# Who issues the first weight chunks, and where the second x part is split, in a one-core fused adaLN + FFN kernel

**Trace summary.** The page is one execution under the profiler, slowest core; times in us unless marked ns, Lnnn a source line. Parts: engine busy times, 40 slices in busy tenths (PEclk is TensorE's granted clock), DMA queues, the critical chain, the costliest instruction groups (busy, mean ns, idle before and its releaser), DMA issues.

```text
span 70.1 us, 1147 instructions
## 1 busy us (share of the span) xinstructions
PE 66.7 (95%) x414; PEld 65.3 (93%) x414; DVE 58.6 (84%) x135; ACT 29.5 (42%) x54; POOL 22.4 (32%) x21
## 2 busy tenths in 40 slices
PE   5999999999999999999999999999999999999950
PEld 5999999999999999999999999999999999788940
DVE  1069999996799999999999996998999987789760
ACT  0633466309990839989995400083300102300000
POOL 4000000799999993000000000000000005999700
PEclk9999999999999999999999999999999999999999
DMA  0799999976000000000000000000000000009974
GB/s 0 188 386 421 415 422 389 431 264 252 4 0 0 0 0 0 0 9 0 5 0 0 0 0 0 0 0 0 0 0 9 0 0 0 5 0 376 372 275 174
DMA packets 3989, 7.71 MB, mean 110 GB/s; under 512 B 528, under 2 KB 1808, under 8 KB 3984
## 3 DMA queue, kind: packets, MB, share of 16 engines
q1 hardware_dynamic: 3696, 7.31, 27.1%
q10 hardware_dynamic: 288, 0.33, 1.5%
HBM read 5.54 MB, written 2.10 MB: 109 GB/s over the span
## 4 chain that ended last, share of the span: by engine, by line
PE 95%; DVE 1%; issue 0%
PE ps L782 43%; PE ps L718 26%; PE ps L811 18%; PE ps L695 4%; PE ps L806 2%; PE ps L698 1%; DVE x_f L689 1%
## 5 line engine op out<-in xcount | busy, mean ns | idle before, releaser
L284 POOL TENSOR_TENSOR b_lo<-b_f,b_hi 128x512 fp32r<-128x512 f32 x1 | 1.3, 1286 | 31.7 <-DVE turn_f L575 31.7
L782 PE MATMUL ps<-t_hi,wm_hi 128*128 128x392 f32 x24 | 8.3, 345 | 0.0
L782 PE MATMUL ps<-t_lo,wm_hi 128*128 128x392 f32 x24 | 8.2, 341 | 0.0
L782 PE MATMUL ps<-t_hi,wm_lo 128*128 128x392 f32 x24 | 8.2, 341 | 0.0
L718 PE MATMUL ps<-wm_hi 128*128 128x256 f32 (+1 forms) x32 | 6.5, 327 | 0.0
L718 PE MATMUL ps<-wm_lo,wm_hi 128*128 128x256 f32 (+1 forms) x32 | 6.3, 320 | 0.0
L274 POOL TENSOR_TENSOR wm_f<-x_f 128x512 f32<-128x512 f32 x2 | 2.6, 1308 | 11.1 <-DMA x_f<-xt 11.1
L718 PE MATMUL ps<-wm_hi,wm_lo 128*128 128x256 f32 (+1 forms) x32 | 6.1, 312 | 0.0
L676 DVE TENSOR_TENSOR x_f<-ps,x_f 128x512 f32<-128x512 f32 x7 | 4.7, 690 | 1.2 <-PE ps L811 1.1
L718 PEld LDWEIGHTS ps<-wm_hi,wm_lo 128*128 128x128 f32 x32 | 5.5, 196 | 0.0
L782 PE MATMUL ps<-r_hi,x_hi 128*128 128x392 f32 x16 | 5.5, 341 | 0.0
(11 more groups left out here) (112 smaller groups left out, 184.9 us busy)
## 6 DMA issues: line engine op xcount, KB each, us to landing
x_f<-xt SPq DMA_DIRECT2D x4, 512.0 KB, 9.3
out<-x_f SPq DMA_DIRECT2D x7, 256.0 KB, 2.1
wm_f<-wm SPq DMA_DIRECT2D x3, 580.0 KB, 5.8
c_f<-ar SPq DMA_DIRECT2D x1, 272.0 KB, 8.6
wm_f<-s SPq DMA_DIRECT2D x2, 128.0 KB, 3.3
turn_f<-s_late SPq DMA_DIRECT2D x1, 256.0 KB, 6.9
bias_all<-bias SPq DMA_DIRECT2D x1, 256.0 KB, 10.4
b_f<-b SPq DMA_DIRECT2D x1, 256.0 KB, 10.0
```

The costliest lines, as they stand in the source:

```text
L284: nc.gpsimd.tensor_tensor(b2_lo[:, :], b2_f[:, :], b2_hi[:, :].bitcast(F32), ALU.subtract).then_inc(b2_lo_done, 1)
L782: mm = nc.tensor.matmul(ps[:, bank, 0:SIDE], left(low_x, t, c), right(low_r, c), start=(clears and c == 0 and n == 0), stop=(c == 1 and n ...
```

**Starting point.**

| what | value |
|---|---|
| median time | 71.74 us |
| profiled execution, its own time | 71.94 us |
| its span | 70.1 us |
| TensorE matmul busy | 66.7 us (95%) |
| VectorE, ScalarE, GpSimd busy | 58.6, 29.5, 22.4 us |
| chain that ended last | TensorE 95%, VectorE 1% |
| granted TensorE clock, 2 us stretches up to 36 us | 1.00 in each |
| DMA from 4 to 14 us | 399 to 425 GB/s in each stretch of 2 us |
| chunk one: its split starts, its first matmul | 6.54 us, 8.44 us |
| chunk two: its split starts, its first matmul | 7.98 us, 11.98 us |
| second product phase that needs the first sum of x: first operand parts ready | 28.93 us, the phase about 31 us |

**Computes.**

```python
h1   = x @ W.T + 2 * lora(x, A1, B1, top2_softmax(x @ Wr1.T + 5 * one_hot(ids)))
out  = x + h1 @ W2.T + b2 + 2 * lora(h1, A2, B2, top2_softmax(h1 @ Wr2.T))
# lora(x, A, B, g) = sum over the 8 experts e of g[e] * (x @ A[e].T) @ B[e].T, with rank 16
```

**Change tried.** Chunk one's transfer (k = 1) moves from SyncE's queue to ScalarE's, behind the two m pieces of chunk zero and ahead of ScalarE's first cast. SyncE waits until the first s piece has landed before it issues chunk two, chunk three and all behind them. The high part of x part one (group 1) is cast after ScalarE's last folded copy, not before the first; its low part is subtracted after the two sums that read the folded blocks' right halves, not before them.

```diff
@@ block.sync
             for h, (a, b) in enumerate(s0_cols):
                 sp.dma_start(wm_f[:, 0, a:b], s0[:, a:b]).then_inc(s0_in[h], 16)
-            for k in range(1, KC):
+            sp.wait_ge(s0_in[0], 16)
+            for k in range(2, KC):
                 sp.dma_start(wm_f[:, k, :], wm[k - 1]).then_inc(wm_in[k], 16)
             sp.dma_start(late_f[:, :, :], s_late).then_inc(late_in, 16)
@@ block.scalar
             for h, (a, b) in enumerate(m0_cols):
                 act.dma_start(wm_f[:, 0, a:b], m0[:, a - S_EARLY:b - S_EARLY]).then_inc(m0_in[h], 16)
+            act.dma_start(wm_f[:, 1, :], wm[0]).then_inc(wm_in[1], 16)
...
             x_high(0)
             act.wait_ge(ar_in, 16)
             nc.scalar.copy(r_hi[:, :, 0:ROUTED], c_f[:, :, 0:ROUTED]).then_inc(ar_hi_done, 1)
-            x_high(1)
             act.wait_ge(c_summed, 1)
...
             for b, n in ((1, 2), (2, 3), (3, 5)):
                 act.wait_ge(c_lo_done, n)
                 c_keep(b, 0)
+            x_high(1)
@@ block.vector
             c_low(3, 0, 5)
             c_low(3, 1, 6)
-            x_low(1)
             dve.wait_ge(c_copied, 3)
             for c in range(2):
                 nc.vector.tensor_tensor(c_f[:, 2 + c, RIGHT:], ps[:, block_banks[2 + c][1], 0:SIDE],
                                         c_f[:, c, RIGHT:], ALU.subtract).then_inc(t_summed, 1)
+            x_low(1)
             dve.wait_ge(c_copied, 4)
```

**Effect.** Change in run time: +0.76%.

The changed kernel took 72.54 us (median of 19 runs, 72.08 to 73.22) against 72.00 us for the kernel before in the same comparison (19 runs, 71.61 to 72.57). The ratio is 1.0076, with a 95% interval of 1.0049 to 1.0104: slower by about 0.55 us. The profiled execution of the changed kernel took 72.38 us, with a span of 70.6 us.

A forecast was written before the change was run, and what follows sets the result against it. TensorE was taken to bound the kernel, at 95% of the chain that ended last. From 71.74 us, 0.1 at the first matmul and about 0.3 less waiting, 0.4 us in all, gave 71.3 us, range 70.85 to 71.8.

The forecast's parts named there:

- The gain at the start: At the first real matmuls, 4.10 to 5.49 us: 0.1 us earlier start and about 0.3 less waiting, 0.4 us in all.
- The moved split costs nothing if it ends in time: Second x part: cast fits into 20.9 to 21.95, subtraction ends near 23.2, needed about 2 us behind 22.66; no cost.
- The way to the other side: Subtraction takes 2.32 us and begins later, TensorE waits 0.9 us at the third tile, then 72.2 us; slower by over 1% 0.06.
- The operands of the later products have about 2 us: Behind the held-back transfers: x, the sums on GpSimd and the later products' operands have about 2 us to spare.
- Behind the first pieces no row shows it waiting: TensorE, 95% of the chain that ended last, waits only at the start; only its earlier start or new waits move the end.

**Why the prediction was wrong.**

The main cause of the loss is VectorE, held off by GpSimd. With the second x part's subtraction moved behind two sums that read PSUM, VectorE's next three operations (this subtraction and two more sums), all with both inputs in SBUF, met GpSimd's last three operations and the two engines took turns. The subtraction went from 1.22 to 1.98 us and the sum behind it from 0.98 to 2.06, and VectorE finished them at 27.5 us and not at 25.8. That made TensorE wait at its transposes, whose input VectorE prepares about 18 us later: the last addition of the kernel ended 0.46 us later in the profiles (68.43 against 67.97), and the median rose from 72.00 to 72.54 us. With GpSimd's three operations cut to 16 of 256 tokens and the rest of the change kept, the kernel took 71.62 us, 0.9955 of the kernel before, against 1.0076 for the change as it is; the same cut in the kernel before gave 0.9993 (0.9952 to 1.0034).

- **The gain at the start was read from a wrong pace.** The prediction took six matmuls between 4.10 and 5.49 us for 0.7 us of work, at 0.11 us each, and the other 0.7 us for waiting, of which the earlier second s piece would take off 0.3 and the first pieces 0.1. But TensorE ran these matmuls at about 0.22 us each, and ones of the same size at 0.12 us later, so that six of them fill 1.3 of the 1.39 us. Its weight loads stood still for 0.08 us in front of the second s piece. The first piece did not come earlier (first matmul at 4.10 and 4.13), and the second was cast 0.56 us earlier. The transfers moved alone took 71.86 us, 0.9962 of before (0.9925 to 1.0000): about 0.27 us less, on the edge of what the runs can tell, and if it is real its reason is open. One small reason the traces show: with one VectorE operation added and the old transfers, TensorE waited 0.24 us for chunk one, and with the new transfers it did in none of three executions.

- **"The moved split costs nothing if it ends in time" failed; this is the step that turned a forecast gain into a loss.** The time by which it had to end was taken from its direct reader on TensorE, the third tile of the first product (the first 128 rows of x that need this part). It did end in time for that: at 23.56 us (21.58 + 1.98), and TensorE goes through that tile without a gap. But VectorE works its list in order, and what had to be in time was everything behind the subtraction in that list. With the split moved alone, and the transfers as they were, the kernel took 72.54 us, 1.0061 of before (1.0027 to 1.0095), so this half carries all of the loss, within the intervals.

- **The danger was seen and put at the wrong place.** The way to the other side was named as "that subtraction takes 2.32 us, as the first did beside GpSimd", with TensorE waiting at the third tile. The mechanism was the right one. The subtraction took 1.98 us, but its lateness was followed through to one reader, and the sums behind it, which the same GpSimd operations hold off in the same way, were left out of the sum. The move made VectorE 1.7 us late at the end of them. The 1.24 us between the forecast 71.3 and the measured 72.54 are thus three terms: 0.26 for a base taken from three runs (71.74 against 72.00), 0.44 for a gain that the whole change did not have, and 0.54 for the net loss.

- **The Trainium skill has the rule.** "SBUF — State Buffer", section "SBUF: two separate sides", calls the port pair that VectorE and GpSimd share an exclusive lock, taken by a VectorE operation with two SBUF inputs (against a GpSimd operation that reads SBUF, as all of these do) or by GpSimd, held for the whole instruction while the other fully blocks. This case's traces agree: after the change GpSimd's operation ends at 22.47 us (21.18 + 1.29), and the subtraction recorded from 21.58 ends at 23.56, 1.1 us behind it, where it takes 1.22 us unheld; GpSimd's operation took the 1.29 us that it takes alone, so the pair was not shared. The two sums that read one input from PSUM took 1.03 us in both kernels, with GpSimd at work beside them.

- **How an order that holds the same work came to cost more.** Before, in the profiled execution, the subtraction began at 20.57 us, a hair ahead of GpSimd's operation at 20.58: GpSimd was the one held (2.35 us and not 1.29), and it then caught up beside the two PSUM sums, from which it takes nothing. After, GpSimd ran beside the PSUM sums in its own time, held nobody there, and was under way when the subtraction came. From the end of the last split of folded blocks to the end of the last sum VectorE needed 5.15 us before (20.66 to 25.81) and 7.14 after (20.38 to 27.52). These 2.0 us stand in three places, whose records overlap by 0.1: 0.76 more on the subtraction, 1.08 more on the first sum, and 0.26 of idle time, in which it waited for ScalarE's moved cast. The hair was luck. In the other executions with the old order the subtraction took 1.30, 1.75 and 2.15 us, and the last of them needed 6.08 us for the same stretch. What the orders don't share is the first sum: 0.97 to 0.98 us in all four with the old order, where the PSUM sums stand in front of it and let GpSimd finish, and 2.06 in both with the new order and GpSimd's full work.

- **"The operands of the later products have about 2 us" was nearly true and not the limit.** The operands of the second and third phase came 1.6 us later and TensorE lost only 0.16 us of weight loading on one of them, near 35.2 us. The short margin was further down: in the kernel before VectorE had idle times of 0.23 and 0.51 us between the additions that lead to the first transpose, so a lateness of 1.63 us there left 0.71 us on the fourth addition, and 0.36 us on the second group of transposes (49.87 against 49.51). Counted from its own first product, TensorE had lost 0.42 us at the first group of transposes and 0.64 at the second, and 0.74 us in the end: the last addition ended 46.05 us behind it and not 45.31.

- **"Behind the first pieces no row shows it waiting", so TensorE bounds the kernel: true for the kernel before, and no protection.** A share of 95% on one engine said that the others were not the limit, not by how much. That distance was about 1.2 us: the last addition of the kernel ended at 67.97 us, and by VectorE's path (first addition at 41.39, and 25.4 us from it to the end, as after the change) it would have been 66.8.

- **Whether the gains add is not shown.** The transfers alone measured 0.9962 and the moved split alone 1.0061, which would make 1.0023; both together measured 1.0076. The difference of 0.005 is no larger than the noise of the three comparisons together (about 0.006). The profiles say why one would expect it: once the end hangs on VectorE, an earlier start of TensorE is worth nothing. With the moved split alone VectorE's first addition came at 43.14 us, with both halves at 43.02, and the ends lie 0.11 us apart.

What stays open: the kernel before with one VectorE operation added lost 1.0123, more than the 1.004 to 1.008 forecast. In its profiled execution the operation itself cost about 0.9 us by an estimate, 69.27 us for the last addition against 68.3 without it; but this execution was late before the operation came, and no other was profiled.

**What to carry to other kernels.**

When an operation moves in an engine's list, don't only ask whether its own reader still gets it in time: follow the whole list behind it to the next place where the bounding engine waits for that engine, and compare the lateness with the idle time which the engine has there. Where VectorE and GpSimd work at once, write down which VectorE operations have both inputs in SBUF and lay GpSimd's operations beside the others (those that read PSUM); an order that looks neutral can change who holds whom. Before counting a stretch as waiting, take the pace of the engine from that stretch and not from a later one. And an operation that takes about twice its usual duration in a trace has probably waited inside its record.

**What the runs showed of the hardware.**

GpSimd and VectorE alternate whole operations. A 128x512 GpSimd operation took 1.29 us alone and 1.8 to 2.4 us when held, a 128x784 VectorE sum 0.97 alone and 1.95 to 2.06 when held, a 128x1024 subtraction 1.22 and up to 2.3; none of these waits is shown as idle time.

The time at which queued transfers arrive varies from one execution to the next, by more than the difference under study. With the old transfers chunk one was first cast at 6.54, 7.26, 8.04 and 7.55 us in four profiled executions, and with the new ones at 7.12, 6.78 and 7.02. The second s piece was cast at 5.04, 4.21, 4.09 and 4.38 us with the old transfers, latest in the execution in which chunk one was earliest, and earliest in the one in which it was latest.

What moved the start of the first product most was neither. In each execution TensorE ran its matmuls at about half their later pace at first and changed at some moment between 4.5 and 6.3 us. With the transfers alone moved, and with one VectorE operation added, the same pairs of 256-column matmuls start like this:

```profile
4.56 0.40 PE L720 MATMUL ps<-wm_lo,wm_hi 128*128 128x256 f32 x2
4.80 0.46 PE L720 MATMUL ps<-wm_hi,wm_lo 128*128 128x256 f32 x2
```

```profile
4.60 0.66 PE L720 MATMUL ps<-wm_lo,wm_hi 128*128 128x256 f32 x2
5.05 0.63 PE L720 MATMUL ps<-wm_hi,wm_lo 128*128 128x256 f32 x2
```

A pair takes 0.24 us in the one (4.56 to 4.80) and 0.45 in the other (4.60 to 5.05). The ratio is that of TensorE's two clock levels, 2.4 and 1.2 GHz, and the trace's list of granted clocks has its first entry, of full clock, at the moment of the change (one trace has no list; there the moment is read from its weight loads, 0.29 us at 4.60 and 0.19 at 4.81). The granted clock of 1.00 that the profile prints for the time ahead of that entry, as in the table of the kernel before, does not show the lower pace. In all seven executions TensorE had been busy with its warm-up on ones since 0.8 us.

| kernel | full pace from | first product |
|---|---|---|
| transfers alone moved | 4.49 | 22.17 |
| split alone moved | 4.8 | 22.26 |
| the change | 4.97 | 22.38 |
| the change, GpSimd's operations cut | 5.28 | 22.48 |
| before | 5.32 | 22.66 |
| before, one VectorE operation added | 6.06 | 23.04 |
| before, GpSimd's operations cut | 6.25 | 22.92 |

The order is the same in both columns but for the kernel with the added operation, whose TensorE also waited 0.24 us for chunk one. Old and new transfers both have early and late changes, so that nothing here ties the moment to the transfers; what sets it is open. The 0.28 us at the first product, read from one pair of traces, is then mostly this: 0.35 us less at half pace (5.32 against 4.97) is worth about 0.17 us and the wait of 0.08 us that went makes it 0.25, by an estimate. The timed runs of the transfers alone give the better number.
